# Moving the gather, the selection and the residual of a mixture-of-experts stage in a two-layer graph network kernel

## What was changed

- The job list has the gather between the shared norm's two sums, the gates after the second, and the hits and weights (`hit`, `coef`) ahead of the experts.
- The loads of the picks' tables are split off (`pick_loads`) and issued by GpSimd after the attention's last product; the one-hot columns are built by VectorE right after the layer norm.
- ScalarE, not VectorE, copies the gathered tokens out of PSUM.
- VectorE makes the selection, the weights, `hot_m` and `sw_wide` before it evicts the shared output, and the share of hits, the scaling of the shared output and the residual sum before the first expert.
- The expert's weight and the division by the hits, which stood on `e_acc` and on each scattered product, go into the one-hot columns (`hot_share`). Each scattered product is added to the residual in one instruction.
- The result is stored in eight blocks, each as soon as it is added.

The diff, cut to its core:

```diff
-                  + norm_jobs("ln3") + [("shared", 8), ("lns", 2), ("so", 8), ("gather", 1),
-                     ("moe_sel", 1), ("onehotT", 1), ("eb3", 1), ("exp", 4 * EXPERTS), ("hit", 1),
-                     ("coef", 1), ("scat", 8)]):
+                  + norm_jobs("ln3") + [("shared", 8), ("sh_sums", 1), ("gather", 1), ("sh_squares", 1),
+                     ("moe_sel", 1), ("so", 8), ("onehotT", 1), ("eb3", 1), ("hit", 1), ("coef", 1),
+                     ("exp", 4 * EXPERTS), ("scat", 8)]):
...
+        hot_share = big[:, 4, 3100:3100 + NC2]
+        idx_wide = big[:, 3, 3072:3072 + P]
+        pick_loads = [(idx_row.bitcast(I32), idx_rows), (idx_col.bitcast(I32), idx_cols),
+                      (gate_w.rearrange("p k n -> p (k n)"), gate_cols), (gate_b, gate_rows)]
+        moe_loads = [(eb_flat, eb12), (sel_gb, sel_rows), (eb3_sb, eb3)]
...
-            sp.wait_ge(out_ready, 1)
-            sp.dma_start(out, RES[1]).then_inc(out_done, 16)
-            sp.wait_ge(out_done, 16)
+            for k in range(KC):
+                await_one(sp, JOB["scat"] + k)
+                sp.dma_start(out[:, k, :], RES[1][:, k, :]).then_inc(out_done, 16)
+            sp.wait_ge(out_done, 16 * KC)
...
+            pool.wait_ge(product_ready, AT["o1", KC - 1] + 1)
+            for dst, src in pick_loads:
+                pool.dma_start(dst, src).then_inc(picks_in, 16)
...
-            norm_sums(sh, sh_sq, HK)
+            feature_major([(ones[:], sh[:, k, :]) for k in range(HK)])
+            pe.wait_ge(operands_ready, stage("gather"))
+            acc = begin()
+            for k in range(KC):
+                for t in range(NT):
+                    mm(acc[:, P * k:P * (k + 1)], tok(4)[:, t, P * k:P * (k + 1)], hot_tok[:, t, :],
+                       t == 0, t == NT - 1, product_ready if (k, t) == (KC - 1, NT - 1) else None)
+            job.next()
+            square_sums(sh_sq, HK)
+            await_one(pe, JOB["gather"])
+            pe.wait_ge(picks_in, 16 * len(pick_loads))
+            acc = begin()
+            for k in range(KC):
+                mm(acc[:, 0:9], moe_x[:, k, :], gate_w[:, k, :], k == 0, k == KC - 1,
+                   product_ready if k == KC - 1 else None)
+            job.next()
             pe.wait_ge(operands_ready, stage("sh"))
...
-            pe.wait_ge(operands_ready, stage("gather"))
...
-            taken_all()
+            await_one(pe, JOB["onehotT"])
+            pe.wait_ge(rows_in, 64 + 16 * len(moe_loads))
             acc = begin()
             for h in range(2):
                 mm(acc[:, 512 * h:512 * h + 512], onehotT, eb3_sb[:, 512 * h:512 * h + 512], True, True,
...
+            pe.wait_ge(operands_ready, stage("hot"))
+            feature_major([(ones[:], hot_m)])
+            feature_major([(sw_wide, hot_m)])
             turns_e = EXPERTS // 2 - 1
...
-            pe.wait_ge(operands_ready, stage("scatter"))
-            feature_major([(ones[:], hot_m)])
-            feature_major([(sw_wide, hot_m)])
+            await_one(pe, JOB["exp"] + 4 * EXPERTS - 1)
             for m in range(KC):
-                feature_major([(e_acc[:, P * m:P * (m + 1)], hot_m)])
+                feature_major([(e_acc[:, P * m:P * (m + 1)], hot_share)])
...
             squares(sh, sh_sq, HK)
-            sqrt_rstd(JOB["lns"] + 1)
+            j = JOB["gather"]
+            act.activation(moe_x.rearrange("p k m -> p (k m)"), out_ready_at(j)[:],
+                           ACT.Copy).then_inc(psum_free[SLOT[j]], 1)
+            sqrt_rstd(JOB["sh_squares"])
...
             v.tensor_copy(onehotT, wide(EXPERTS)[:, 0:P]).then_inc(freed(), 1)
             v.tensor_copy(e_acc, wide()).then_inc(freed(), 1)
+            v.tensor_scalar(halves(mu[:]), product(), 1.0, None, ALU.max).then_inc(freed(), 1)
+            v.drain()
+            v.reciprocal(mu[:], mu[:])
+            v.drain()
+            v.tensor_tensor(halves(rstd[:]), product(), halves(mu[:]), ALU.mult).then_inc(freed(), 1)
+            v.scalar_tensor_tensor(hot_share, hot_m, mix_w[:, 1:2], mu[:], ALU.mult, ALU.mult)
+            v.drain()
+            for k in range(KC):
+                v.scalar_tensor_tensor(B2[:, k, :], rstd[:], 1.0, B2[:, k, :], ALU.add, ALU.mult)
+            v.drain()
+            for k in range(KC):
+                v.tensor_tensor(RES[1][:, k, :], RES[1][:, k, :], B2[:, k, :], ALU.add)
             v.drain()
...
-            for k in range(KC):
-                v.tensor_tensor(halves(tmp_a[:, 0:NC2]), product(), halves(mu[:]),
-                                ALU.mult).then_inc(freed(), 1)
-                v.drain()
-                ins = v.tensor_tensor(RES[1][:, k, :], RES[1][:, k, :], tmp_a[:, 0:NC2], ALU.add)
-                v.drain()
-            v.engine_nop().then_inc(out_ready, 1)
+                v.tensor_tensor(halves(RES[1][:, k, :]), product(), halves(RES[1][:, k, :]),
+                                ALU.add).then_inc(freed(), 1)
```

More of the change, by code:

```diff
@@ L168 @@
            "rank_v", "passed_v", "found_k", "found_v", "y", "passed_f", "found_f", "rank_f", "x_ffn0",
-           "x_mixed1", "sh", "gather", "onehot"]
-          + [f"z{e}" for e in range(EXPERTS)] + ["scatter"])
+           "x_mixed1", "gather", "sh", "onehot", "hot"]
+          + [f"z{e}" for e in range(EXPERTS)])
 def output_job(f, step):
@@ L451, in gps_kernel @@
         rows_in = sem("rows_in")
-        out_ready = sem("out_ready")
+        picks_in = sem("picks_in")
         out_done = sem("out_done")
@@ L565, in gps_kernel @@
         onehotT = big[0:EXPERTS, 4, 2900:2900 + P]
-        moe_loads = [(idx_row.bitcast(I32), idx_rows), (idx_col.bitcast(I32), idx_cols),
-                     (gate_w.rearrange("p k n -> p (k n)"), gate_cols), (gate_b, gate_rows),
-                     (eb_flat, eb12), (sel_gb, sel_rows), (eb3_sb, eb3)]
+        hot_share = big[:, 4, 3100:3100 + NC2]
[3 more added lines that the diff above has]
+        moe_loads = [(eb_flat, eb12), (sel_gb, sel_rows), (eb3_sb, eb3)]
         def await_taken(eng, n):
@@ L840, in _ @@
                 heads_rest(hp)
-            for name, m in IN_TURN[KC + AHEAD:]:
+            for name, m in IN_TURN[KC + AHEAD:2 * KC + AHEAD]:
+                weights_low(name, m)
+            pool.wait_ge(product_ready, AT["o1", KC - 1] + 1)
+            for dst, src in pick_loads:
+                pool.dma_start(dst, src).then_inc(picks_in, 16)
+            for name, m in IN_TURN[2 * KC + AHEAD:]:
                 weights_low(name, m)
@@ L996, in _, with square_sums @@
             squares = Count()
-            def norm_sums(src, sq, kc):
-                feature_major([(ones[:], src[:, k, :]) for k in range(kc)])
+            def square_sums(sq, kc):
                 acc = begin()
@@ L1362, in _ @@
                 held[0] += 1
-            pe.wait_ge(operands_ready, stage("gather"))
-            acc = begin()
-            for k in range(KC):
[L1367 to L1370, removed]
-            taken_all()
[L1372 to L1377, removed]
             pe.wait_ge(operands_ready, stage("onehot"))
@@ L1909, in layernorm @@
                     v.tensor_tensor(dst[:, k, :], src[:, k, :], mu[:], ALU.subtract).then_inc(to_scalar, 1)
+                assert job.n == JOB["gather"]
+                job.next()
                 if unbiased:
@@ L2546, in _ @@
             norm("ln3", None, 4)
+            v.wait_ge(picks_in, 16 * len(pick_loads))
+            v.tensor_copy(idx_wide, idx_row.bitcast(I32))
+            v.tensor_copy(idx_f, idx_col.bitcast(I32))
+            v.drain()
+            v.tensor_scalar(idx_wide, idx_wide, float(N - 1), 0.0, ALU.min, ALU.max)
+            v.drain()
+            for t in range(NT):
+                ins = v.tensor_scalar(hot_tok[:, t, :], idx_wide[0:T, :], token_id[0:T, t:t + 1], None,
+                                      ALU.is_equal)
+            ins.then_inc(operands_ready, 1)
             for c in range(HK):
@@ L2556, in _ @@
             v.memset(c3, 0.0).then_inc(rows_free, 1)
[L2557 to L2564, removed]
-            v.drain()
-            v.tensor_scalar(tmp_a[:, 0:P], tmp_a[:, 0:P], float(N - 1), 0.0, ALU.min, ALU.max)
-            v.drain()
[L2568 to L2572, removed]
             v.tensor_tensor(score, wide()[:, 0:9], gate_b[:, 0:9], ALU.add).then_inc(freed(), 1)
@@ L2605, in _ @@
             v.tensor_scalar(mix_w, mix_w, c3, None, ALU.mult)
+            v.tensor_scalar(c0, idx_f[:, 1:2], 0.0, None, ALU.is_equal)
+            v.tensor_scalar(c1, idx_f[:, 0:1], 1.0, None, ALU.add)
+            v.drain()
+            v.tensor_scalar(c2, c1, c0, -1.0, ALU.mult, ALU.add)
+            v.tensor_scalar(c3, mix_w[:, 0:1], -1.0, None, ALU.add)
+            v.drain()
+            v.tensor_scalar(hot_m, iota_n[:], c2, None, ALU.is_equal)
+            v.tensor_scalar(sw_wide, ones[:], c3, None, ALU.mult).then_inc(operands_ready, 1)
+            for m in range(KC):
```

(14 more changed lines are left out.)

## What the kernel has to compute

```python
def _forward(x, ...):                      # x: normed, token-major
    x1 = x @ sw1.T + sb1                   # the shared branch, 512 hidden values
    x2 = x @ sw2.T + sb2
    sh = _ln(silu(x1) * x2, s_ln_g, s_ln_b)
    shared_out = sh @ sw3.T + sb3
    x_moe = x[index_b, index_t]            # 128 picked tokens
    shared_scores = sigmoid(x_moe @ sg_w.T + sg_b)
    expert_scores = sigmoid(x_moe @ eg_w.T + eg_b)          # 8 experts
    top1_idx = argmax(expert_scores + exp_bias, axis=-1)
    top1_score = take_along_axis(expert_scores, top1_idx[:, None], axis=-1)
    weights = softmax(concatenate([shared_scores, top1_score], axis=-1), axis=-1)
    shared_w, expert_w = weights[:, 0], weights[:, 1]
    shared_moe_out = shared_out[index_b, index_t] * shared_w[:, None]
    h1 = einsum('md,ehd->meh', x_moe, ew1) + eb1
    h2 = einsum('md,ehd->meh', x_moe, ew2) + eb2
    z = _ln(silu(h1) * h2, sel_ln_g, sel_ln_b)
    out_all = einsum('meh,edh->med', z, ew3) + eb3
    expert_out = take_along_axis(out_all, top1_idx[:, None, None], axis=1)[:, 0]
    expert_moe_out = expert_out * expert_w[:, None]
    return shared_out.at[index_b, index_t].set(shared_moe_out + expert_moe_out)
# the layer ends with x = x + _forward(layernorm(x), ...)
```

## The kernel as it stood

| | before |
|---|---|
| device time, median of 3 runs | 3217.81 us (3212.32 to 3221.01) |
| the profiled execution's own time | 3216.59 us |
| its span | 3214.7 us |
| TensorE (PE) busy in the span | 2897.6 us (90%) |
| VectorE (DVE) busy in the span | 1206.8 us (38%) |
| mean granted TensorE clock | 0.952 of full speed |

### One profiled run, no edit

How to read it: one execution, slowest core, us unless ns; L and a number is a source line. 1 busy time by engine, 2 the same in 40 slices (tenths; PEclk the granted TensorE clock), 3 DMA queues, 4 the chain that set the end, 5 groups by cost and what they waited for, 6 DMA issues and landing times.

```text
span 3214.7 us, 43309 instructions
## 1 busy us (share of the span) xinstructions
PE 2897.6 (90%) x14679; PEld 2218.6 (69%) x14680; DVE 1206.8 (38%) x1764; ACT 560.1 (17%) x761; POOL 818.3 (25%) x649
## 2 busy tenths in 40 slices
PE   6999699999999999998798999998969999887995
PEld 4546366679999999896566666667648777885442
DVE  7304466555333332264433334223443206212225
ACT  1111223422211111120101010201112213110110
POOL 0677556623222222231310100100013213210000
PEclk9999789999999999998899999999979999998998
DMA  5223402131122111221788999407931111111772
GB/s 153 60 54 80 119 27 72 49 86 45 52 62 63 53 53 47 104 96 64 220 247 258 300 284 301 134 4 224 317 110 40 66 57 48 46 60 43 252 251 96
DMA packets 116124, 377.69 MB, mean 117 GB/s; under 512 B 31254, under 2 KB 31935, under 8 KB 114321
## 3 DMA queue, kind: packets, MB, share of 16 engines
q1 hardware_dynamic: 82442, 301.18, 29.1%
q0 software_dynamic: 32688, 63.94, 7.7%
q10 hardware_dynamic: 850, 10.56, 0.8%
HBM read 343.90 MB, written 31.50 MB: 117 GB/s over the span
## 4 chain that ended last, share of the span: by engine, by line
PE 65%; DVE 9%; POOL 7%; DMA 6%; DVEq 6%; issue 5%; ACT 1%; SPq 0%; ACTq 0%
PE pair L855 63%; POOL edge_records L670 6%; DMA ring<-in_tree_w 4%; DVE big L2128 2%; DVEq L2115 1%; DVE big L2268 1%; DVEq L2264 1%; DVEq L2270 1%; DMA big<-in_x_rows 1%; DVE asum L2259 1%; PE pair L900 1%; PE pair L1021 1%; DVE big L1860 0%; ACT big L1589 0%; DMA big<-rows_xn,hid_plan_heads 0%
## 5 line engine op out<-in xcount | busy, mean ns | idle before, releaser
L855 PE MATMUL pair<-big,ring 128*128 (+1 forms) x3712 | 699.5, 341 | 56.1 <-issue 21.3
L855 PEld LDWEIGHTS pair<-big,ring 128*128 128x128 f32 x3712 | 553.0, 197 | 224.4 <-issue 125.1
L855 PE MATMUL pair<-ring,big 128*128 128x512 f32 (+1 forms) x704 | 315.6, 606 | 7.3 <-DVE big L2639 7.3
L855 PE MATMUL pair<-ring,hid_plan_heads 128*125 128x512 f32 x576 | 277.5, 605 | 16.4 <-DVE big L2128 11.9
L855 PEld LDWEIGHTS pair<-ring,big 128*128 128x128 f32 (+1 forms) x704 | 133.0, 192 | 180.6 <-issue 174.3
L855 PE MATMUL pair<-mean_high,low 128*128 128x314 f32 x1024 | 232.4, 309 | 0.0
L713 POOL TENSOR_TENSOR low<-ring,high_tmp_a 128x1024 fp32r<-128x1024 f32 x36 | 102.2, 2839 | 428.2 <-ACT high_tmp_a L1643 428.2
L670 POOL DMA_INDIRECT edge_records<-big x160 | 191.7, 1198 | 56.9 <-issue 56.9
L689 POOL TENSOR_SCALAR asum<-iota_n,asum 128x125 bf16<-128x125 f32 x236 | 170.5, 733 | 113.5 <-PE pair L900 111.8
L855 PE MATMUL pair<-big 125*128 125x128 f32 (+9 forms) x862 | 173.9, 355 | 27.1 <-DVE tmp_a L2690 11.8
L2128 DVE TENSOR_TENSOR big<-pair,big 125x1024 f32 x144 | 176.3, 1224 | 46.4 <-PE pair L855 37.2
(11 more groups left out here) (462 smaller groups left out, 4362.8 us busy)
## 6 DMA issues: line engine op xcount, KB each, us to landing
ring<-in_tree_w SPq DMA_DIRECT2D x288, 512.0 KB
ring<-in_wts SPq DMA_DIRECT2D x276, 512.0 KB
counts_spill<-big POOLq DMA_DIRECT2D x1, 5349.1 KB, 29.1
edge_records<-big POOLq DMA_INDIRECT x160
gate_spill<-big ACTq DMA_DIRECT2D x1, 2504.0 KB
big<-in_xT POOLq DMA_DIRECT2D x1, 2504.0 KB, 11.4
xn_spill<-big POOLq DMA_DIRECT2D x1, 2504.0 KB, 17.4
residual_spill<-big POOLq DMA_DIRECT2D x1, 2504.0 KB, 8.0
```

Of the source, the lines that this page charges most:

```text
L855: ins = pe.matmul(o, lhsT, rhs, start=start, stop=stop)
```

## On the chip

Faster: a run takes 1.6% less time than it did.

The changed kernel took 3163.40 us (median of 6 runs, 3156.09 to 3168.66), against 3214.35 us for the kernel before (6 runs on the same chip): the ratio is 0.9838, with a 95% interval of 0.982 to 0.9856. It is faster by 51 us, with 46 to 58 us in the interval. Its profiled execution took 3162.50 us with a span of 3160.7 us.

A forecast was written before the change was run, and what follows sets the result against it. TensorE and VectorE were taken to wait on each other in turns, with the weight stream not the limit. Middle -15.7 us and tail -32.4 us sum to -48 us from 3217.8 us: 3170 us, range 3161 to 3184 us.

The forecast's parts named there:

- VectorE's serial end: Tail after the last expert addition: 46.4 us before to shrink to 14 us, so -32.4 us.
- the selection runs beside the shared output: Between the shared output's end and the experts' products: 19.8 us shrink to about 1.4 us, -18.4 us.
- a later start of the shared output: Before the shared output: the gather delays the norm's sum of squares to near 2899.4 instead of 2894.4, +5 us.
- the clock that was to come back: First 39 us of the experts: some 4.5 us lost at granted clock 0.88 should return without TensorE's long idle.
- the two sums placed ahead of them: Start of the experts: sums of hits and weights put ahead cost half of 4.47 us, +2.2 us.
- Its middle: From the shared norm into the experts: later shared output, closed wait, two sums and returning clock together, -15.7 us.
- The way to slower: Over 208 us of experts: clock falls from 0.97 to 0.74, costing 65 us, for 3235 us; given little, slower 0.02.
- The residual work ahead of the experts: VectorE before the first expert: added residual work, about 23 us, ends before hidden values need it.

## Review

### Why the prediction was right in sum, and which of its steps missed

The forecast was 3170 us, 48 us less than before, with 3161 to 3184 us as its range. Measured were 3163.4 us and, in a repeat, 3165.0 us, 51 and 46 us less than the kernel before beside them.

**The main cause: VectorE's serial end was taken off the end of the span.** From the last addition of an expert to the span's end the kernel took 46.4 us before and 13.5 us after, 32.9 us of the 43.0 us that were saved between the shared norm and the end. With the sums of hits, the reciprocal, the scaling and the residual sum alone put back behind the experts this stretch took 31.2 us again and the kernel 3181.8 us; with the store alone put back into one piece it took 18.6 us. So the moved work is 17.7 us of the end and the overlapped store 5.2 us. VectorE's end in the kernel before (start us, length us, engine, line, operation, count, idle before), where `mu` holds the hits and then their reciprocal and `tmp_a` a scaled scattered block:

```profile
3168.34 1.22 DVE L2642 TENSOR_TENSOR big<-pair,big 128x1024 f32<-128x1024 f32 x1 [7.23 <-PE pair L855]
...
3174.42 0.81 DVE L2676 TENSOR_SCALAR mu<-pair 128x626 f32<-128x626 f32 x1 [2.55 <-PE pair L855]
3175.32 4.07 DVE L2678 RECIPROCAL mu<-mu 128x626 f32<-128x626 f32 x1
...
3180.93 5.86 DVE L2685 TENSOR_TENSOR big<-big,rstd 128x626 f32<-128x626 f32 x8
3186.86 5.86 DVE L2688 TENSOR_TENSOR big<-big 128x626 f32<-128x626 f32 x8
3192.64 0.80 DVE L2690 TENSOR_TENSOR tmp_a<-pair,mu 128x626 f32<-128x626 f32 x1
...
3206.06 0.81 DVE L2693 TENSOR_TENSOR big<-big,tmp_a 128x626 f32<-128x626 f32 x1
```

The other 10 us are read from the traces before and after: the eight scattered blocks, two VectorE instructions each, took 14.2 us from the first scaling on and now 9.6 us from TensorE's first product, and 2.3 us of forming masks plus 2.5 us of waiting for the hits' product stood between the experts and the rest. The prediction put this end at 14 us and the gain at 32.4 us, by the rows of each piece. That step was right.

**The second cause: the selection runs beside the shared output.** The wait between the shared output and the experts shrank from 19.8 to 1.1 us; the prediction had 18.4 us for it, the measurement 18.7 us (20.7 us against a repeat of the kernel before). The price, a later start of the shared output because the gather stands between the norm's two sums, was forecast at 5 us and measured at 4.5 us (6.1 us against that repeat). With gather and selection alone put back behind the shared output, that wait was 17.9 us, the norm took 4.5 us less, and the part from the norm to the end took 13.2 us more. Both steps were right.

**The step that failed: the clock that was to come back.** The prediction said that TensorE would enter the experts without its long idle, win back 4.5 us of low clock, and pay 2.2 us for the two sums placed ahead of them: 2.3 us less in all. From the experts' first product to the last addition the changed kernel took 210.6 us in both of its profiles, where the kernel before took 207.5 us (206.8 us in its repeat): 3.1 us more. The shared output took 0.5 to 1.0 us more. The long wait was gone, but the clock fell all the same. TensorE had run at its full 2.4 GHz through the end of the shared output; then came this product, the first of the experts, 8 rows deep and behind a break of 1.04 us:

```profile
2936.62 2.29 PE L864 MATMUL pair<-big 8*128 8x512 f32 x4 [1.04 <-DVE big L2626]
```

About 1.5 us into it the clock fell to 1.2 GHz, and it stayed there for 7 us, with TensorE busy throughout. In these windows of the changed kernel (us; length, TensorE's busy time and instructions, granted clock, DMA share, GB/s) the granted clock is the third number from the end:

```profile
2930.00:2938.00 8.00, 6.96 (x25) 1.00 0.06 26
2938.00:2945.00 7.00, 7.00 (x13) 0.51 0.24 75
2945.00:2978.00 33.00, 32.10 (x75) 1.00 0.73 237
```

In the kernel before the clock had fallen during the selection and stayed low for the first 9.1 us of the experts:

```profile
2960.86:2969.95 9.09, 9.09 (x11) 0.50 0.01 2
2970.00:3000.00 30.00, 30.00 (x70) 1.00 0.76 246
```

A product of 128 by 313 took 2.45 us at 1.2 GHz here and 1.22 us at 2.4 GHz elsewhere in these runs. So half of the 9.1 us, 4.5 us, was lost before, and half of the 7 us, 3.5 us, was still lost after: by this estimate about 1 us came back. In the execution with the store in one piece the fall lasted 3.4 us, and the experts took 207.2 us:

```profile
2947.20:2950.60 3.40, 3.40 (x7) 0.50 0.51 154
2950.60:2985.00 34.40, 33.73 (x80) 1.00 0.68 225
```

The Trainium skill's page "TensorE: Matmul & The Clock Gate" says in its part on the clock gate that the clock follows how busy the engine has been recently. The trace agrees in direction for the start of the experts: the fall stood behind a break and a product of 8 rows, the rise behind unbroken work. Why so short a break was enough here, and what set the length of the fall, no run shows.

The two sums occupied 4.3 us (2938.84 to 2943.17) because they lay in that fall. Their own price was sized well: between two executions in which the fall lasted 3.4 and 3.2 us, the unbroken line of products at the start of the experts took 38.21 us with the sums in it and 36.10 us with the sums and the residual work behind the experts, 2.1 us less. The rest of the 3.1 us lies for the most part in later turns of the expert loop. Of six turns three ran for 24.87 us at a granted clock of 0.93 instead of 23.15 us at 1.00. Before it was one turn and, by as much, one output product of an expert (8.84 instead of 7.15 us); in the repeat of the kernel before and in the execution with one store it was two turns. For the slow turns TensorE's waits give no reason, since none in that stretch was over 1.5 us and they stood in fast and slow turns alike.

**What the forecast owed to other things.** Its middle came out at 10.0 us instead of 15.7 us in the two profiles of the changed kernel, so that the changed stage gave 43 us and not 48 us; with the experts of the one-store execution it would be some 3 us more. What the medians gained beyond that, 46 and 51 us in all, no step of the forecast had named, so that its nearness to them is in part luck; 43 us alone would have left the time inside the range, at 3174.8 us. The first profiled execution of the changed kernel was 11 us ahead before any changed product ran, in the part of the program that holds the routed tree's steps, and that of the repeat 1.4 to 2.9 us. How much of what lies beyond the 43 us is systematic is open: the kernel before scattered by 13 us among its 13 runs.

**The way to slower** was a clock that would fall to 0.74 through all the experts, for 65 us. The granted clock over the experts after the first was 0.97 against 0.98 before, so this did not occur; its direction did, in three turns of 1.7 us each, one more than in the other executions named above.

**The residual work ahead of the experts** was put at about 23 us and said to end before the hidden values need VectorE. Its instructions, from the largest of the hits to the residual sum, took 18.3 us. It did end in time in the changed kernel, as its timeline shows:

```profile
2953.97 5.86 DVE L2639 TENSOR_TENSOR big<-big 128x626 f32<-128x626 f32 x8
...
2960.38 0.69 DVE L2647 TENSOR_TENSOR tmp_b<-pair,tmp_a 128x512 f32<-128x512 f32 x1 [0.55 <-PE pair L864]
...
2965.39 0.49 DVE L2668 TENSOR_SCALAR tmp_b<-tmp_b,small 128x512 f32<-128x512 f32 x1
...
2976.44 0.66 PE L1417 MATMUL pair<-ident,tmp_b 128*128 128x128 f32 x4
```

The last residual sum ended at 2959.83 us and VectorE took up the first expert's hidden values at 2960.38 us, after 0.55 us of idling. TensorE turned to the result of that only at 2976.44 us, and it was ready at 2965.88 us. In the execution with one store, where the low clock was shorter (3.4 us against 7 us), the residual sum ended at 2968.63 us, 1.1 us after that expert's products, and TensorE ran on without a pause. So being late by this much cost nothing; how much longer the work could have been, no run tested.

### What to carry to other kernels

Look at the end of a program for work that needs nothing of the last products: a sum with a residual, a reciprocal, masks, weights. Each microsecond of it moved under a stage that another engine bounds is a microsecond of the span, as long as what it pushes back is still ready when the other engine asks for it; here 18.3 us of VectorE's work went under TensorE's first products of the experts, and the first expert's values were ready 10.6 us before TensorE needed them. Do not count on the clock coming back because one long wait is closed: here it fell behind a break of 1.04 us. If the same product can be scaled on its small side (a one-hot row of 626) instead of on its outputs, the last stage keeps one instruction per block, and its store can follow block by block. When a profile's gain is larger than the stretches that were changed can show, compare the start of the changed stage in both before crediting the change, and repeat both kernels.

### What the runs showed of the hardware that was not expected

- A store of 313 KB issued by SyncE landed after 2.2 us, one of 2504 KB after 7.3 us: an eighth of the bytes took three tenths of the time. The Trainium skill's page "DMA: Bandwidth & Descriptors" gives, in the anatomy of one DMA and for the path of GpSimd, a fixed 2.0 us and bytes over 436 GB/s. By that the two would take 2.7 and 7.9 us, an estimate; these stores of SyncE took 0.5 and 0.6 us less, and agree in kind.
- Two products of 128 by 313 with two halves each took 2.45 and 2.29 us ahead of the experts, where the granted clock was 0.50, and 1.22 us each when put back right behind the experts, where it was 1.00. The same instructions cost twice as much.
- VectorE's reciprocal of 128 by 626 took 4.07 us, against 0.81 us for taking the larger of a PSUM product and 1 at the same size. In the end of the kernel before it was the longest single instruction, and it stands in the shared norm as well, where it is the longest piece of the 9.4 us that TensorE of the changed kernel waits there.
